# A decoder block on eight cores: scores in two 64-row parts of the array, and work moved to GpSimd and ScalarE

## The diff under test

The two groups of a pair go to rows 0 to 49 and 64 to 113 of the array, with two maximum rows each. Their matmuls read only their own rows, so the queries need no zeros. Score tiles for the maxima alternate between the groups. In the first stage the maxima go on with block-diagonal queries, which GpSimd copies. The maxima rows come in with 12 DMAs in place of 6. The squares and their sums move from ScalarE to GpSimd, as a multiplication and an addition, with a cast for pieces that are not kept. The row normalisation goes from VectorE to GpSimd, the high parts of the two turned tiles from VectorE to ScalarE, and the second of these comes at step 9 instead of 7.

```diff
+
+HROWS = 64
+COLS = REP * SEQ
+TILES_G, REST_G = divmod(COLS, P)
+FULL, REST = 2 * TILES_G, 2 * REST_G
 PER_PAIR = FULL * UNITS + 1
 MAXIMA = PAIRS * PER_PAIR
...
-MROW_DMAS = 2 * (PAIRS + 1)
+MROW_DMAS = 2 * 2 * (PAIRS + 1)
 KST_DMAS = 2 * TERMS
-QST_DMAS = 2 * TERMS + TERMS
+QST_DMAS = 2 * TERMS
...
-            at = STACK * group + HD * r
...
         for r, kind in enumerate((0, 1, 0)):
-            at = STACK * group + HD * r
+            at = HROWS * group + HD * r
             src = qparts[kind, b].rearrange("a (g d i) t -> g d a (i t)", g=2, i=REP)[group]
-            cols = slice(group * REP * SEQ, (group + 1) * REP * SEQ)
-            queue.dma_start(queries[at:at + HD, :, cols].bitcast(F32), src).then_inc(loaded, 16)
-            if group == 1:
-                rest = rest_queries[at:at + HD, :, (UNITS - 1) * REST:UNITS * REST].bitcast(F32)
-                queue.dma_start(rest, src[:, :, REP * SEQ - REST:REP * SEQ]).then_inc(loaded, 16)
+            queue.dma_start(queries[at:at + HD, :, :].bitcast(F32), src).then_inc(loaded, 16)
+
+
+def copy_rest(pool, queries, rest_queries, group):
+
+    rows = slice(HROWS * group, HROWS * group + STACK)
+    at = (UNITS - 1) * REST + group * REST_G
+    return pool.tensor_copy(rest_queries[rows, :, at:at + REST_G], queries[rows, :, TILES_G * P:COLS].bitcast(F32))
...
     for r, (rows, rest) in enumerate((high, low)):
-        to = queries[2 * STACK + r:2 * STACK + r + 1, part * PAIRS:(part + 1) * PAIRS, :].bitcast(F32)
-        for a in range(PAIRS):
-            queue.dma_start(to[:, a, 0:FULL * P], rows[a * FULL:(a + 1) * FULL, :].bitcast(F32)).then_inc(loaded, 16)
-        queue.dma_start(to[:, :, FULL * P:COLS], rest[:, :].bitcast(F32)).then_inc(loaded, 16)
+        for group in range(2):
+            at = HROWS * group + STACK + r
+            to = queries[at:at + 1, part * PAIRS:(part + 1) * PAIRS, :].bitcast(F32)
+            for a in range(PAIRS):
+                first = a * FULL + group * TILES_G
+                queue.dma_start(to[:, a, 0:TILES_G * P], rows[first:first + TILES_G, :].bitcast(F32)).then_inc(loaded, 16)
+            queue.dma_start(to[:, :, TILES_G * P:COLS], rest[:, group * REST_G:(group + 1) * REST_G].bitcast(F32)).then_inc(loaded, 16)
...
     pair, rest = divmod(rest, PER_PAIR)
+    if rest == FULL * UNITS:
+        return h, pair, FULL, 0
+    rest, group = divmod(rest, 2)
     tile, unit = divmod(rest, UNITS)
-    return h, pair, tile, unit
+    return h, pair, group * TILES_G + tile, unit
 
 
 def scores_to_reduce(nc, out, queries, rest_queries, keys, tile, unit):
 
     if tile < FULL:
-        return nc.tensor.matmul(out[:, 0:UN[unit]], queries[:, tile * P:(tile + 1) * P], keys[:, U0[unit]:U0[unit] + UN[unit]],
+        group, t = divmod(tile, TILES_G)
+        rows = slice(HROWS * group, HROWS * group + STACK)
+        return nc.tensor.matmul(out[:, 0:UN[unit]], queries[rows, t * P:(t + 1) * P], keys[rows, U0[unit]:U0[unit] + UN[unit]],
                                 start=True, stop=True)
 
+    return rest_to_reduce(nc, out, rest_queries, keys)
+
+
+def rest_to_reduce(nc, out, rest_queries, keys):
+
+    rows = slice(0, HROWS + STACK)
     for unit in range(UNITS):
         at = (UNITS - 1 - unit) * REST
-        done = nc.tensor.matmul(out[0:UNITS * REST, 0:UR], rest_queries[:, at:at + UNITS * REST], keys[:, R0[unit]:R0[unit] + UR],
+        done = nc.tensor.matmul(out[0:UNITS * REST, 0:UR], rest_queries[rows, at:at + UNITS * REST], keys[rows, R0[unit]:R0[unit] + UR],
                                 start=unit == 0, stop=unit == UNITS - 1)
     return done
...
                 elif step == "max":
                     if at[0] == 0:
                         pe.wait_ge(kst0_in, 16 * KST_DMAS)
-                        pe.wait_ge(qst0_in, 16 * QST_DMAS)
+                        pe.wait_ge(diag_done, 4)
                     _, pair, tile, unit = maximum(at[0])
                     out, full = use(s)
-                    scores_to_reduce(nc, out, qst0[:, pair, :], qrest0[:, pair, :], kst0[:, pair, :], tile, unit).then_inc(full, 1)
+                    rows = slice(0, HROWS + STACK)
+                    if tile < FULL:
+                        group, t = divmod(tile, TILES_G)
+                        cols = slice(group * COLS + t * P, group * COLS + (t + 1) * P)
+                        nc.tensor.matmul(out[:, 0:UN[unit]], qdiag0[rows, pair, cols], kst0[rows, pair, U0[unit]:U0[unit] + UN[unit]],
+                                         start=True, stop=True).then_inc(full, 1)
+                    else:
+                        rest_to_reduce(nc, out, qrest0[:, pair, :], kst0[:, pair, :]).then_inc(full, 1)
...
+                elif step == "copy_queries":
+
+                    pool.wait_ge(qst0_in, 16 * QST_DMAS)
+                    pool.wait_ge(qst0_ready, 3)
+                    for group in range(2):
+                        rows = slice(HROWS * group, HROWS * group + STACK)
+                        nc.gpsimd.tensor_copy(qdiag0[rows, :, group * COLS:(group + 1) * COLS], qst0[rows, 0:PAIRS, :].bitcast(F32)
+                                              ).then_inc(diag_done, 1)
+                        pool.wait_ge(diag_done, 2 * group + 1)
+                        copy_rest(nc.gpsimd, qst0, qrest0, group).then_inc(diag_done, 1)
+                        pool.wait_ge(diag_done, 2 * group + 2)
...
-        AFTER = {2: "o_turned", 4: "proj", 6: "norm", 7: "x2_turned"}
+        AFTER = {2: "o_turned", 4: "proj", 6: "norm", 9: "x2_turned"}
...
                 for group in range(2):
-                    done = nc.tensor.matmul(ps_st[0:KTN[k], pair, group, 0:REP * SEQ], kst[h % SLOTS][:, pair, K0[k]:K0[k] + KTN[k]],
-                                            qst[h // HALVES % QB][:, h % HALVES * PAIRS + pair, group * REP * SEQ:(group + 1) * REP * SEQ],
-                                            start=True, stop=True)
+                    rows = slice(HROWS * group, HROWS * group + STACK + 2)
+                    done = nc.tensor.matmul(ps_st[0:KTN[k], pair, group, 0:REP * SEQ], kst[h % SLOTS][rows, pair, K0[k]:K0[k] + KTN[k]],
+                                            qst[h // HALVES % QB][rows, h % HALVES * PAIRS + pair, :], start=True, stop=True)
                 done.then_inc(st_full[pair], 1)
...
+            def high_turned(step, full, high_done, high):
+
+                act.wait_ge(full, step[1] + 1)
+                nc.scalar.copy(high, ps_mx[:, place[step] % MX, 0:CH * SEQ].rearrange("p (c q) -> p c q", c=CH)).then_inc(high_done, 1)
+
...
-                    if square_at(i) + 1 == s and i + STAGES < len(PIECES):
-
-                        act.wait_ge(squared, i - CH + 1)
+                    if size_at(i) + 1 == s and i + STAGES < len(PIECES):
+
+                        act.wait_ge(sized, i - CH + 2)
                         act.wait_ge(piece_kept, kept(i))
                         load_piece(nc.scalar, i + STAGES)
-                    if square_at(i) == s:
-                        act.wait_ge(piece_in[i % STAGES], 16 * (i // STAGES + 1))
-                        if i > CH:
-                            act.wait_ge(squared, i - CH)
-                        nc.scalar.activation(squares[:, :], stage[:, i % STAGES, :], ACT.Square, accum_out=size[:, i - CH:i - CH + 1]
-                                             ).then_inc(squared, 1)
...
-            def split_turned(step, full, high_done, high, low):
+            def low_turned(step, high_done, high, low):
 
                 kind, b = step
                 turned = ps_mx[:, place[step] % MX, 0:CH * SEQ].rearrange("p (c q) -> p c q", c=CH)
-                dve.wait_ge(full, b + 1)
-                nc.vector.tensor_copy(high, turned).then_inc(high_done, 1)
                 dve.wait_ge(high_done, b + 1)
                 nc.vector.tensor_tensor(low, turned, high.bitcast(F32), ALU.subtract).then_inc(mx_read, 1)
...
-            def norm(b):
-                dve.wait_ge(rstd_done, b + 1)
-                nc.vector.tensor_scalar(x2[:, b, :], x2[:, b, :], mv[:, 0:1], rstd[:, :], ALU.subtract, ALU.mult).then_inc(x2_done, 1)
...
+                pool.wait_ge(rstd_done, b + 1)
+                nc.gpsimd.tensor_scalar(x2[:, b, :], x2[:, b, :], mv[:, 0:1], rstd[:, :], ALU.subtract, ALU.mult).then_inc(x2_done, 1)
...
+                pool.wait_ge(piece_in[i % STAGES], 16 * (i // STAGES + 1))
                 if to_keep(i):
                     keep(i)
+                if i >= CH:
+                    kind, at, _ = PIECES[i]
+                    if to_keep(i):
+                        pool.wait_ge(piece_kept, kept(i))
+                        value = (gate_h if kind == "gate" else up_h)[:, at, :].bitcast(F32)
+                    else:
+                        value = squares[:, :]
+                        pool.wait_ge(sized, i - CH + 1)
+                        nc.gpsimd.tensor_copy(value, stage[:, i % STAGES, :]).then_inc(valued, 1)
```

(113 more changed lines are left out.)

10 lines of the change are left out of this document (5 added, 5 removed).

## The computation

```python
x = layernorm(x + self_attention(x))            # x: (32, 100, 512), 32 heads of 16
h = x * rsqrt(mean(x * x) + eps) * ln_w
q = h @ wq.T                                    # 32 heads of 16
k, v = ctx @ wk.T, ctx @ wv.T                   # ctx: (32, 1444, 512), 8 heads of 16, each used by 4 query heads
attn = softmax(q @ k.T / sqrt(16)) @ v
x = layernorm(x + attn @ wo.T)
f = silu((x @ gate.T) * gscale) * ((x @ up.T) * uscale)   # integer weights, 1792 features
x = layernorm(x + (f @ down.T) * dscale)
```

## Where the time went without the edit

| | before |
|---|---|
| time, median of 3 runs | 618.17 us (612.2 to 634.45) |
| profiled execution, its time | 612.2 us |
| its span on the slowest core | 610.4 us |
| busy PE / DVE / ACT / POOL | 521.3 / 334.9 / 288.4 / 147.4 us |
| exp, ScalarE (`c_prob`) | 192 of 839 ns, 156.8 us |
| row maxima, VectorE (`c_pmax`) | 252 of 651 ns, 150.5 us |
| values, TensorE (`c_ps_pv`) | 768 of 507 ns, 83.5 us busy |

### One profiled run, no edit

One profiled execution on the slowest core, in us unless ns is written; L12 is line 12 of the kernel. 1 busy time (PEld: TensorE's weight loads), 2 busy tenths in 40 slices (PEclk: granted clock), 3 DMA queues, 4 the chain that ended last, 5 costly groups with the idle time before them and its releaser, 6 DMA issues. The chain is left out here.

```text
span 610.4 us, 8698 instructions; the slowest of 8 cores (595.3 to 610.4 us)
## 1 busy us (share of the span) xinstructions
PE 521.3 (85%) x3161; PEld 354.8 (58%) x3161; DVE 334.9 (55%) x591; ACT 288.4 (47%) x467; POOL 147.4 (24%) x179
## 2 busy tenths in 40 slices
PE   2769899698898873599999999999999997499991
PEld 2657666477666653255556555555556433488880
DVE  2434345443376661398777878877778301143336
ACT  3310554535344111246778577767876883132220
POOL 1220676877455310620000101010000000000005
PEclk9888999999898998599999999999999998599997
DMA  8470364574742016981719263654521200241201
GB/s 188 145 243 18 98 198 123 152 141 124 171 138 79 33 47 81 168 153 34 128 51 141 65 108 85 111 108 78 114 53 40 63 1 2 86 139 52 53 0 54
DMA packets 35080, 59.01 MB, mean 97 GB/s; under 512 B 9929, under 2 KB 20874, under 8 KB 35034
## 3 DMA queue, kind: packets, MB, share of 16 engines
q1 hardware_dynamic: 29418, 48.18, 35.6%
q10 hardware_dynamic: 5616, 10.23, 6.8%
HBM read 49.10 MB, written 9.19 MB: 95 GB/s over the span
## 5 line engine op out<-in xcount | busy, mean ns | idle before, releaser
L1408 ACT ACTIVATE c_prob<-c_ps_st 120x800 f32<-120x800 f32 (+1 forms) x192 | 156.8, 839 | 84.1 <-PE c_ps_st L1320 80.0
L1438 DVE TENSOR_REDUCE c_pmax<-c_ps_mx 128x1 f32<-128x480 f32 (+1 forms) x252 | 150.5, 651 | 41.9 <-PE c_ps_mx L120 41.2
L1334 PE MATMUL c_ps_pv<-c_prob,vaug 120*17 120x400 f32 (+1 forms) x768 | 83.5, 507 | 0.4 <-ACT c_prob L1408 0.4
L1000 POOL TENSOR_TENSOR e_cx_l<-e_cx_f,e_cx_h 128x480 fp32r<-128x480 f32 (+1 forms) x48 | 60.7, 1274 | 46.8 <-ACT e_cx_h L762 45.8
L120 PE MATMUL c_ps_mx<-c_kst,qst 96*128 96x480 f32 (+3 forms) x108 | 39.2, 416 | 7.3 <-DMA c_kst<-kparts_scratch 6.3
L72 PE MATMUL e_ps_x<-e_xT_h,e_w_h 128*128 128x400 f32 (+2 forms) x64 | 23.8, 372 | 20.7 <-DVE e_w_l L828 9.0
L1320 PE MATMUL c_ps_st<-qst,c_kst 128*120 128x400 f32 (+1 forms) x144 | 41.2, 367 | 0.0
L1549 POOL CAST gate_h<-c_stage 128x512 fp32r<-128x512 int32 x12 | 7.4, 614 | 126.8 <-DMA c_stage<-gate 126.8
L1320 PEld LDWEIGHTS c_ps_st<-qst,c_kst 128*120 128x120 f32 (+1 forms) x144 | 23.6, 182 | 22.2 <-issue 19.9
L1789 DVE SCALAR_TENSOR_TENSOR f_hid<-f_ps_u,f_us,f_act_g 128x400 f32<-128x400 f32 x14 | 8.9, 634 | 49.4 <-PE f_ps_u L1719 49.4
L762 ACT CAST e_cx_h<-e_cx_f 128x480 fp32r<-128x480 f32 (+1 forms) x36 | 21.4, 601 | 25.5 <-PE e_ps_v L642 25.5
(11 more groups left out here) (213 smaller groups left out, 1092.5 us busy)
## 6 DMA issues: line engine op xcount, KB each, us to landing
e_cx_f<-ctxT SPq DMA_DIRECT2D x32, 240.0 KB, 3.8
c_kst<-kparts_scratch SPq DMA_DIRECT2D x30, 180.5 KB, 7.5
e_cx_f<-ctxT SPq DMA_DIRECT2D x16, 242.0 KB, 3.3
f_stage<-down SPq DMA_DIRECT2D x14, 256.0 KB, 2.7
c_stage<-gate ACTq DMA_DIRECT2D x13, 256.0 KB, 2.9
c_stage<-up ACTq DMA_DIRECT2D x13, 256.0 KB, 2.8
c_stage<-down ACTq DMA_DIRECT2D x13, 256.0 KB, 2.8
kst<-kparts_scratch SPq DMA_DIRECT2D x18, 180.5 KB, 6.6
```

The lines of the kernel that those rows point to most:

```text
L1000: nc.gpsimd.tensor_tensor(cx_l[:, n % CX, 0:w], cx_f[:, n % CF, 0:w], cx_h[:, n % CX, 0:w].bitcast(F32), ALU.subtract).then_inc(cx_split, 1)
L1334: done = nc.tensor.matmul(ps_pv[32 * c:32 * c + VW, 0:REP * SEQ], vaug[0:KTN[k], b, k, GROUPS * part + c, :], prob[0:KTN[k], s % 2, c, :], ...
L1408: nc.scalar.activation(prob[0:KTN[k], s % 2, 2 * pair:2 * pair + 2, :], ps_st[0:KTN[k], pair, :, 0:REP * SEQ], ACT.Exp).then_inc(exp_done[ ...
L1438: nc.vector.reduce_max(out, scores, AX.X).then_inc(mx_read, 1)
```

## Forecast, written ahead of the run

TensorE was taken to bound the cross attention, then VectorE: 0.38 us off some 80 steps, 30 us, some 5 us from last steps without maxima, about 2 us lost to query copies; 618 − 33 = 585 us, range 562 to 608.

## Timing with the edit

New time over old: 1.0728, so slower.

The change made the kernel slower: 664.6 us (median of 12 runs, 653.8 to 680.24) against 618.17 us (13 runs, 610.74 to 638.76), a ratio of 1.0728 with a 95% interval of 1.0651 to 1.0805. Runs in which one die lagged behind the other are left out of that ratio.

A forecast was written before the change was run, and what follows sets the result against it.

The forecast's parts named there:

- a step's time after the change: Cross attention: 2.25 us with three banks and round trips, 0.38 us less on some 80 steps, 30 us in all.
- its way to the slower side: Row-part matmuls run one after the other, GpSimd falls behind, ScalarE waits: 0.15 us more a step, 632 us; slower-by-over-2% chance 0.04.
- Overlap of the row parts: Cross attention scores and maxima: full overlap frees 0.57 us a step in scores, about half that in maxima; TensorE under 2.0 us.
- VectorE as the next limit: Cross attention after overlap: VectorE, busy 2.1 us a step, drops to 2.0 us as casts and normalisation move off it.
- The copies of the queries: Copies before the first maxima: expected to cost about 2 us.

## Afterwards

### Why the prediction was wrong

The prediction was 585 us, in a range of 562 to 608; the change measured 664.6 us, slower by a ratio of 1.0728.

**The main cause is the clock of TensorE.** The scores in two 64-row parts of the array left it at 1.2 GHz, half clock, for long stretches of the cross attention. In the profile after, a step (one tile of 120 or 121 keys) took 4.1 us in a stretch at half clock and 2.4 us in stretches at full clock, against 2.8 us before, at full clock. On the slowest core the exps of the cross attention spanned 315.5 us at a mean clock of 0.69, in place of 261.6 us at 0.98. With the row parts alone, and no work moved, the kernel took 649.66 us against 614.54 us; with the moved work alone it took 619.06 us, at a clock of 0.93 or more on all cores of the profiled execution. That is 35 us and 5 us of the 46 us by which the whole change was slower. With the matmul work cut to about what overlap leaves but kept in all rows, the clock held, at 0.93 or more, and the kernel took 588.94 us. With the whole change and the value matmuls issued twice, the clock was full as well, and the kernel took 653.44 us despite some 63 us of added TensorE work.

**The clock fell after waits, and was long in coming back.** All kernels enter the cross attention at half clock, and TensorE then waits for the first keys. From the first exp it took 11 to 15 us to reach full clock on every core where the scores were in all rows (the kernel before, the moved work alone, the run with less work), 67 to 70 us after the change, and 30 to 111 us with the row parts alone, with TensorE busy for nearly all of it once the keys had come. Later in the cross attention of the change, each fall came after TensorE had waited 0.5 us or more, mostly for VectorE's reductions or for the maxima rows; the kernel before had no wait that long there. The run with less work in all rows had waits of up to 1.5 us and falls too, but its clock was back within 7 us of each, save after one wait of 5.6 us near the end, when it took 10. After the change it stayed at half for up to 72 us. With the row parts and the values issued twice, the first return took 19 to 38 us. So a wait alone does not cost the clock for long: what keeps it at half is the row parts with this little work beside them. That the waits make it fall was not tried, and with filling matmuls in all rows it also fell with none.

**The step that failed: a step's time after the change was summed at the full clock of before.** The prediction summed 2.25 us a step from engine times read at full clock in two windows of before, and took that clock as given for the kernel after. It weighed no rival in which the clock falls; its way to the slower side was GpSimd falling behind, at 632 us. That did not happen: a square and its sum took 1.04 and 1.28 us a piece, 2.3 us, and with the cast at most 2.9 us where 3.3 had been estimated, and all of the moved work alone moved the time by 0.8%.

**Overlap of the row parts: right.** The forecast had the two groups' matmuls run at the same time, and 0.38 us less a step. In a stretch at full clock the matmuls behind a score pair started 0.29 us after it instead of 0.46, and a step took about 0.4 us less.

**VectorE as the next limit: in part, and its size was off.** The prediction spread the maxima over all steps, 2.6 a step, and took 2.0 us of VectorE and 2.25 us in all. The last steps have no maxima; the others have 38 in 12, 3.2 a step. With TensorE's work cut in all rows, VectorE was busy for 90.33 of 100 us and a step took 2.45 us. TensorE was to fall under 2.0 us a step; its records filled 47.13 of the 48 us at full clock after the change, 2.3 us a step. The ends of matmuls are modelled in these records, so which of the two sets the pace there is not shown. Both the steps before, taken as 2.63 us (2.8 us where maxima are), and those after were too short, so that the difference of 0.4 us was near by two errors that cancel, which is luck.

**What the change would have been worth at full clock** was not measured. An estimate for the slowest core: at a mean clock of 0.69, some 195 of its 315.5 us were at half clock, TensorE idle in about 18 of them. The other 177 us hold work that takes 2.4 / 4.1 of that at full clock, 104 us, which leaves a span of about 242 us, 20 us less than the 261.6 us before; by the same working the eight cores gain 13 to 22 us, and not 33. That is near 600 us, inside the range but above the 585 us. The run with less work took 588.94 us, but it left out part of the computation and had not the longer wait for the keys that stands below.

**Small terms.** Two waits were not in the sum. The first maxima waited 13.0 to 14.0 us for their keys on the eight cores, in place of 6.2 to 6.8 us: after the change the load of the keys waits until two stretches of rows in their buffer are filled with ones, and so it was issued 6 us after the stage's first instructions and not with them. The longest wait of TensorE on the slowest core, after and then before:

```profile
PE c_ps_mx L134 <- DMA c_kst<-kparts_scratch: 13.1, 1, 13.1
```

```profile
PE c_ps_mx L120 <- DMA c_kst<-kparts_scratch: 6.3, 1, 6.3
```

And TensorE waited for the last of the maxima rows, 7.0 us in two waits on the slowest core, where the profiled execution of the kernel before had none. The moved work alone, with six DMAs for these rows and not twelve, had one such wait of 3.9 to 4.6 us on three of the eight cores, so not all of it is due to their number. The copies of the queries, priced at 2 us, don't show: the first exp came at 230 to 244 us on the eight cores, against 231 to 246 us before. The row normalisation took 2.08 us on GpSimd and 0.54 us on VectorE.

**What stays open.** Two overlapped matmuls of 50 rows and one matmul over all rows take about the same time, and only the first kept the clock at half for long. They differ in more than their rows: of the block-diagonal matmul half meets zeros in the queries, so the two overlapped ones do twice the useful multiplications in that time. Whether the rows of a matmul, its weights, its zeros, the change several times a step between matmuls in row parts and in all rows, or something else is what counts was not isolated. The run with less work in all rows also left data stale and scaled the exps down, so its operands differ from the real ones. That the scores and not the maxima lose the clock, or the reverse, was not tried.

### What to carry to other kernels

When a change makes TensorE's matmuls smaller or packs them, write the sum twice, at full clock and at half, and look at the granted clock before anything else; a fast stretch of the trace shows what the change is worth, the clock line whether it will be paid. A TensorE that the records show busy throughout is no proof of full clock. Before a second engine's share is called free, count its work over the steps that have it, not over all steps.

### What the runs showed of the hardware

- The clock stood at half with TensorE busy in all records. With the row parts alone it did for 88 us, TensorE busy in 87.62 of them. The Trainium skill (TensorE: Matmul & The Clock Gate, Part 1: The HAM clock gate) says that the default state is the throttled one and that activity releases it. The two levels agree, 0.50 and 1.00 of 2.4 GHz here, and so does the release within 11 to 15 us with matmuls in all rows; that a busy engine is enough does not, as measured by its records.
- More TensorE work came at no cost in time here. Issuing the value matmuls twice added some 63 us of work at full clock, and the kernel took 653.44 us, against 664.6 us with them once, measured on another occasion; their ratios to the kernel before, 1.0587 and 1.0728, have intervals that overlap.
- With a filling matmul in all 128 rows ahead of each maxima tile, a matmul in 48 rows started 0.70 us after one of 480 columns in all rows, at half clock, with weight loads of 0.29 us that did not overlap. Where all matmuls used all rows, in the kernel before, matmuls of 512 columns started 0.23 us apart at full clock with loads of 0.16 us under them.
- Two matmuls in different 64-row parts cost about the time of one, at full clock: 0.29 us from the start of the pair to the next start, 0.28 us for a single matmul of 400 columns in all rows (in the run with less work), and 0.46 us for two of those in the kernel before.
